# TensorE's side products of steps 2 to 10 ahead of the spread of B, and the router's logits ahead of the last gate block

### What is the reference?

```python
h = onehot(x) @ W
# Mamba: d_inner 384, 16 states, conv of 4 taps, dt rank 48
xin, res = split(layernorm(layernorm0(h)) @ in_proj_w.T)
xin = silu(causal_conv(xin) + conv_b)
dt, Bm, Cm = split(xin @ x_proj_w.T)
delta = softplus(dt @ dt_proj_w.T + dt_proj_b)
h_t = exp(delta_t * A) * h_{t-1} + delta_t * B_t * u_t      # for each of 384 channels and 16 states
y = sum_n(h_t * C_t) + u * D
h = h + (y * silu(res)) @ out_proj_w.T
# mixture of experts
tokens = layernorm(layernorm0(h)); logits = tokens @ router_w
gates = the two best softmax(logits), scaled to sum 1
h = layernorm0(h) + residual + sum_e gates_e * (silu(tokens @ w1_e) @ w2_e)
```

### What does the change do?

In steps 2 to 10 of each chunk the spread of B for state n+3 is issued behind the step's side products and still ahead of the addition of hc. The first two steps and the last five keep the old order. In step 10 the logits of the previous chunk come first, then the spread, then the third gate block (RES2) of the next chunk; before, it was the spread, RES2, logits. The numbering of the work buffers follows. No instruction is added or taken away.

```diff
@@ number_uses
-        order += (after[:1] + before[:2] + after[1:7] + before[2:4] + after[7:] + before[4:5] + later[:5]
+        order += (after[:1] + before[:2] + after[1:7] + before[2:5] + after[7:] + later[:5]
                   + before[5:] + later[5:])
@@ TensorE's scan_chunk(c)
                 for n in range(N):
-                    if n + AHEAD < N or more:
+                    light = 1 < n < 11
+                    if not light and (n + AHEAD < N or more):
                         broadcast_b(c, n + AHEAD)
                     if n == 0 and begun:
                         skip(c)
@@
                         if n == 8:
                             project_dt(c + 1, 2)
-                        if n == 10:
-                            project_in(c + 1, "RES2", MT + 2)
                     if begun and n == 10:
                         route(c - 1)
+                    if light and (n + AHEAD < N or more):
+                        broadcast_b(c, n + AHEAD)
+                    if more and n == 10:
+                        project_in(c + 1, "RES2", MT + 2)
                     if most:
                         if n == 11:
                             turn(c + 2, 0)
```

### What does the profiler show before the change?

How to read it: one execution, slowest core, us unless ns; L and a number is a source line. 1 busy time by engine, 2 the same in 40 slices (tenths; PEclk the granted TensorE clock), 3 DMA queues, 4 the chain that set the end, 5 groups by cost and what they waited for, 6 DMA issues and landing times. The chain is left out here.

```text
span 1179.3 us, 14394 instructions
## 1 busy us (share of the span) xinstructions
PE 1090.8 (93%) x4514; PEld 641.6 (54%) x4514; DVE 818.7 (69%) x1148; ACT 706.3 (60%) x1361; POOL 684.6 (58%) x336
## 2 busy tenths in 40 slices
PE   9998899899889899989989987787999999999995
PEld 3333344435435344444543533333788988999885
DVE  5499899899999989989999998999341111111111
ACT  2766668758967966875875793454543444444440
POOL 6666566566686677667658667666433333333333
PEclk9999899899989989989989997888999999999998
DMA  2111411321241141142133115155178877888772
GB/s 70 50 39 36 108 36 53 83 64 54 68 111 43 54 116 67 38 96 89 37 80 98 61 37 131 58 143 153 52 177 189 205 193 189 191 199 205 187 175 24
DMA packets 92684, 119.65 MB, mean 101 GB/s; under 512 B 9970, under 2 KB 81090, under 8 KB 92608
## 3 DMA queue, kind: packets, MB, share of 16 engines
q1 hardware_dynamic: 75616, 94.16, 28.3%
q0 software_dynamic: 16992, 24.58, 11.0%
HBM read 92.87 MB, written 17.95 MB: 94 GB/s over the span
## 5 line engine op out<-in xcount | busy, mean ns | idle before, releaser
L631 POOL TENSOR_TENSOR hc<-hst,c_bc 128x1536 f32<-128x1536 f32 x126 | 434.4, 3447 | 232.4 <-DVE hst L1621 232.4
L1226 PE MATMUL y_ps<-hc,ident 128*128 128x512 f32 x756 | 376.2, 636 | 0.0
L1226 PEld LDWEIGHTS y_ps<-hc,ident 128*128 128x128 f32 x756 | 147.0, 202 | 175.6 <-issue 174.3
L663 POOL DMA_INDIRECT out<-ys,token x72 | 111.8, 1553 | 197.0 <-issue 105.7
L1636 DVE TENSOR_TENSOR dbu<-du,b_bc 128x1536 f32<-128x1536 f32 x128 | 221.1, 1728 | 2.3 <-PE b_bc L1210 2.2
L924 ACT ACTIVATE decay_ps<-delta,a_neg 128x512 f32<-128x512 f32 x256 | 169.5, 683 | 81.0 <-DVE hst L1621 80.1
L1047 ACT ACTIVATE xp<-tr,affine 64x256 f32<-64x256 f32 (+3 forms) x160 | 77.5, 536 | 138.3 <-PE tr L1336 137.7
L1621 DVE TENSOR_TENSOR_SCAN hst<-decay_ps,h_last,dbu 128x512 f32<-128x512 f32 x128 | 155.9, 1259 | 4.1 <-ACT decay_ps L924 4.1
L1621 DVE TENSOR_TENSOR_SCAN hst<-decay_ps,dbu 128x512 f32<-128x512 f32 x128 | 148.3, 1200 | 11.7 <-ACT decay_ps L924 11.5
L1358 PE MATMUL hp<-xp,w_sb 64*128 64x256 f32 (+1 forms) x1440 | 154.6, 367 | 0.0
L1358 PEld LDWEIGHTS hp<-xp,w_sb 64*128 64x128 f32 x1440 | 127.9, 190 | 20.2 <-issue 8.0
(11 more groups left out here) (243 smaller groups left out, 1343.8 us busy)
## 6 DMA issues: line engine op xcount, KB each, us to landing
c_bc<-c_scratch SPq DMA_DIRECT2D x64, 512.0 KB, 3.7
w_sb<-w SPq DMA_DIRECT2D x40, 576.0 KB, 5.3
w_sb<-w SPq DMA_DIRECT2D x40, 288.0 KB, 4.1
w_sb<-w SPq DMA_DIRECT2D x40, 192.0 KB, 4.0
xt<-lists SPq DMA_DIRECT2D x32, 197.0 KB, 4.5
du<-sp_one POOLq DMA_DIRECT2D x7, 768.0 KB, 8.2
delta<-du POOLq DMA_DIRECT2D x7, 768.0 KB, 5.7
w_sb<-w SPq DMA_DIRECT2D x40, 96.0 KB, 4.0
```

The source lines that it names most:

```text
L631: nc.gpsimd.tensor_tensor(hc[:, n % HS, :, :], hst[:, n % 2, :, :], c_bc[:, (n // CG) % 2, n % CG:n % CG + 1, :].broadcast_to([P, MT, CH]) ...
L663: nc.gpsimd.indirect_dma_start(out, bass.IndirectOffsetOnAxis(token[:, j % 4, t:t + 1], 0), ys[:, j % 4, t, :], None, bounds_check=TOK - 1 ...
L1226: mm = nc.tensor.matmul(y_ps[:, m, :], ident[:, :], hc[:, n % HS, m, :], start=False, stop=(n == N - 1))
```

### How long did it take before?

| what | us |
|---|---|
| time, median of 3 runs | 1177.68 (1173.99 to 1178.55) |
| the profiled execution's own time | 1181.03, span 1179.3 |
| TensorE matmul busy | 1090.8 (93%) |
| VectorE busy | 818.7 (69%) |
| ScalarE busy | 706.3 (60%) |
| GpSimd busy | 684.6 (58%) |
| mean granted clock of TensorE | 0.944 |

### What happened to the run time?

Change in run time: -0.51%.

The kernel after takes 1170.55 us (median of 16 runs, 1167.66 to 1174.31), the kernel before in the same comparison 1177.49 us. The ratio is 0.9949, with a 95% interval of 0.9938 to 0.9960, so it is faster by 6.9 us.

A forecast was written before the change was run, and what follows sets the result against it. VectorE was taken to set the pace during the scan, TensorE's order counting only through VectorE's waits. The terms -12.3 + 6 + 4 and about -1 gave about -3.5 us: 1174 us from 1177.7, range 1167 to 1183.

The forecast's parts named there:

- The logits' wait goes: In the scan, with two items fewer in front of the logits, nearly all of VectorE's 12.3 us wait for them goes.
- About 6 us comes back as a wait for the DMA of delta: The next chunk's delta arrives by DMA two steps later: about 1.2 us new wait in each of five chunks, some 6 us.
- About -1 for short waits for the spread behind late logits: VectorE's short waits for the spread of B (b_bc) behind late logits were to shrink, about -1 us.
- Steps 2 to 5 cost about 4 us net: Early in a chunk, products ahead of the spread make VectorE wait: net 0.4 to 1.0 us in six chunks, about 4 us.
- Steps 6 to 9 cost nothing: In steps 6 to 9 the spread has 2.5 us and more of slack, so the new order costs nothing.
- The two wrong costs: The new wait for the DMA of delta, some 6 us, and early-chunk waits for the spread, about 4 us net.

### Why was the prediction right, and where its steps were not?

The prediction was 1174 us with a range of 1167 to 1183, and 1170.55 was measured: faster, as forecast, by 6.9 us (0.51%) where 3.5 was forecast. It gave 0.45 to a change within 0.5% and 0.32 to faster by more, and the interval of the ratio (0.9938 to 0.9960) lies across that border.

**The main cause** is the new order in step 10: the router's logits (the product whose result VectorE needs) now stand ahead of the spread of B and of the gate product RES2. VectorE's waits for the logits in the scan fell from 12.3 us to 0. The new order in step 10 alone took 1170.46 us (ratio 0.9946), and the one in steps 2 to 9 alone 1178.64 us (1.0014), so the whole gain lies in that step. Part of the 12.3 us comes back as other waits and as longer work of VectorE: in the two profiles its idle time from 60 us to its last gating product fell by 9.4 us (42.4 to 33.0), its busy time grew by 2.8 us, and the scan was 6.6 us shorter.

It is not that the logits fill TensorE's idle time there. They wait for ScalarE to write their input, and TensorE is idle for 1.6 to 2.4 us in front of them, against 2.0 to 2.4 us in front of the spread before. Nor does the change win time at the full clock: the mean granted clock is 0.949 over the 16 runs of the kernel after, and 0.949 over 24 runs of the kernel before.

The clock is a second lever, next to the order. In the profile before, TensorE's granted clock fell in chunk 3 to half at 413.3 us, behind the idle time that ended at 411.5, and stayed there for some 10 us, so that the logits took 4.2 us (2.5 at the full clock) and the next addition of hc 5.4 (2.7). Three matmuls that nobody reads, put in front of the spread of step 10 in the kernel before, gave 1172.35 us (0.9943), though they delayed the spread; the mean granted clock of all runs rose from 0.950 to 0.968, and the time at the half clock in the scan was 68 us instead of 116. So the clock alone can bring a gain of this size. RES2 moved there, with the logits last as before, gave 1170.54 us (0.9934) at a clock of 0.962. The Trainium skill, page "TensorE: Matmul & The Clock Gate", section "A second HAM failure mode: psum-queue depth-cycling", describes short idle times between groups of matmuls of another kernel, after which the clock swings between its two levels. This trace agrees in the swing: the granted clock goes between 1.00 and 0.50, and the same logits matmul takes 0.39 and 0.59 us.

The clock can also take the gain away. With the spread first and then logits and RES2, VectorE never waited for the logits either, but there was no gain (0.9993). TensorE took 77.1 us for the work of step 10 in six chunks, against 69.8 us for the same products with the logits ahead of the spread, and the mean clock was 0.946 against 0.955. Why the clock falls sooner in one order than in the other stays open. The length of the idle time does not settle it: in the kernel before, the idle time in front of the spread was 2.4 us in chunk 2, where the logits ran at the full clock, and 2.0 us in chunk 3, where they did not.

How the gain divides between the order and the place at which the half clock falls is known only roughly. From one first gating product to the next, the chunks with 10.2 us at the half clock behind step 10 took 97.0 to 98.0 us before (chunks 1 and 3 to 6) and 95.8 to 97.3 us after (chunks 1, 2, 5 and 6): at the same length of half clock the new order is mostly the shorter one. Chunk 2 before, with the full clock there, took 95.4 us. This rests on one profiled execution of each kernel.

**The logits' wait goes** was right: 12.3 us in the scan became 0. The prediction read it as two items too many in front of the logits, and putting the logits first is what gained. It missed the clock, though the trace of the kernel before shows what it did. The timeline of the kernel before, the last logits matmuls and what follows on VectorE, in chunk 1 and in chunk 2:

```profile
225.05 0.59 PE L1174 MATMUL work<-router_b,xm_b 64*128 64x8 f32 x2
...
225.68 0.19 DVE L1520 COPY prob<-work 128x32 f32<-128x32 f32 x1 [2.65 <-PE work L1174]
...
319.16 0.39 PE L1174 MATMUL work<-router_b,xm_b 64*128 64x8 f32 x2
...
319.58 0.19 DVE L1520 COPY prob<-work 128x32 f32<-128x32 f32 x1
```

In the chunk where the logits ran at the full clock, VectorE did not wait for them, in the old order of work.

**"About 6 us comes back as a wait for the DMA of delta"** was wrong for this kernel: that wait was 4.8 us before and 4.9 after, and 3.8 of it lie in chunk 0, where there are no logits. What came back took other names: in chunks 1 to 6, 8.0 us of waits for the spreads that TensorE issues in steps 10 and 11, since the addition of hc of step 10 still ran at the half clock (5.3 us) in front of the next spread, and 2.4 us for decays, since RES2 was now last and ScalarE waited for it. The chain of the DMA exists: with RES2 moved in front of the spread, which was then nearly on time (1.8 us), the wait for delta was 10.1 us, of which 5.8 in the later chunks.

**"About -1 for short waits for the spread behind late logits"** was wrong in sign. Such waits were 2.0 us before, for spreads issued in step 11, and the waits for the spreads of steps 10 and 11 were 8.3 us after.

**"Steps 2 to 5 cost about 4 us net"** was wrong in size. The mechanism is there: VectorE waits 7.5 us for the spreads of steps 2 and 3, 2.1 us in the worst chunk, as forecast. But they replace 11 us of waits for decays in the same chunks, so little is lost. With the new order in steps 2 to 9 alone the kernel was 0.14% slower, about 1.6 us: VectorE then waited longer for the logits (15.8 us), and its own work took 3.5 us longer between the first and the last gating product (638.6 us against 635.1), which the prediction did not count. With step 10 changed too, steps 2 to 9 make no difference that shows (0.9949 with them, 0.9946 without), and with the new order in steps 6 to 10 alone the kernel was no faster (0.9967).

**"Steps 6 to 9 cost nothing"** held: in the kernel after VectorE never waits for a spread that TensorE issues in steps 4 to 9.

The two wrong costs, 10 us in sum, stood where 10.4 us of other waits really came back, 8.0 us for the spread and 2.4 for decays, so the errors largely cancelled in the sum. That the time came out close is in part luck.

### What carries over to other kernels?

Put the product that the engine which sets the pace waits for first in its step; here that was worth 0.5% of the kernel. Then look for idle time of TensorE ahead of long work, and at the granted clock of the stretch behind it. If the clock falls to half there, try to move a product that is ready into the idle time: a gate product that VectorE does not wait for was worth 0.7% here (0.9934), and unread matmuls 0.6% (0.9943). Check in the trace that the moved product really starts in the idle time; the logits hardly did, since their input came late. Before counting a wait as a gain, ask which wait ends next: in a chain of three engines at the same pace it mostly changes its name (with the order spread, logits, RES2 the 12.3 us for the logits became 2.6 to 3.9 us of waits for decays and for the spread in each of six chunks).

### What did the hardware show that was not expected?

Unread matmuls made the kernel faster: there were three more in each of seven chunks, and the time fell from 1178.82 to 1172.35 us in the same comparison. The half clock, once granted, lasted between 3 and 14 us in chunk 3 (3.4 with the unread matmuls, 6.8 after, 10.2 before, 13.7 with spread, logits, RES2), and TensorE was busy throughout those stretches. It also differs where the order of work is the same: between chunks of one execution (none behind step 10 of chunk 2 before, 10.2 us in its neighbours), and between kernels whose chunk 0 has the same order, where one product of six records took 4.26 us in the kernel before and 2.74 us in the one with spread, logits, RES2, and the first gating product came 2.4 us apart.
